# Feed-forward products of a token layer by pairs of groups, and the norm behind them begun by pairs

## What was changed

The first product takes two groups at once: eight matmuls of 512 columns, each into a bank of its own, instead of sixteen of 256; it waits until GpSimd has finished both groups. The Gelu goes bank by bank. The second product takes a pair of groups in four quarters (two halves of the hidden features, two sets of tokens), each quarter waiting for its own Gelu, with two matmuls for the two groups under each quarter's weights. The norm behind it (of the next layer, or the one after the last layer) has a mixed order: the variance of the first group stands ahead of the last quarter of the second pair, the spread of the first group ahead of the variance of the last. The squares of groups 0 to 2 are products on GpSimd; those of group 3 stay on ScalarE. The norm ahead of the feed-forward part stays as it was.

```diff
+        def pair_bank(g, i):
+            return ps[:, 512 * (4 * (g // 2) + i):512 * (4 * (g // 2) + i + 1)]
...
         @block.gpsimd
+            def square(l):
+                for g in range(G - 1):
+                    pool.wait_ge(s_x, (2 * l + 1) * G + g + 1)
+                    nc.gpsimd.tensor_tensor(part(sqT, g), part(xT, g), part(xT, g), ALU.mult).then_inc(s_sqp, 1)
...
         @block.scalar
-                for g in range(G):
-                    act.wait_ge(s_ff, l * G + g + 1)
-                    for c in range(2):
-                        nc.scalar.activation(part(gl, g, 4)[:, 2 * GW * c:2 * GW * (c + 1)].rearrange("p (a n) -> p a n", a=2),
-                                             bank(g, 0, 0, 1024).rearrange("p (a n) -> p a n", a=2)[:, :, GW * c:GW * (c + 1)],
-                                             ACT.Gelu, bias=wl[:, l, W_B1 + c:W_B1 + c + 1]).then_inc(s_gl, 1)
+                for g in (0, 2):
+                    for i in range(4):
+                        act.wait_ge(s_ff, 2 * G * l + 2 * g + i + 1)
+                        nc.scalar.activation(part(gl, g // 2, 8)[:, 2 * GW * i:2 * GW * (i + 1)], pair_bank(g, i),
+                                             ACT.Gelu, bias=wl[:, l, W_B1 + i // 2:W_B1 + i // 2 + 1]).then_inc(s_gl, 1)
+                preload(ACT.Sqrt)
+                deviation(2 * l + 2, s_var, s_ln, (0, 1))
+                square(2 * l + 2, (G - 1,))
+                deviation(2 * l + 2, s_var, s_ln, (2, 3))
...
         @block.vector
+            def norm_behind(l):
+                n = 2 * l + 2
+                for g in range(G - 1):
+                    reciprocal(n, g)
+                scale(n, 0)
+                reciprocal(n, G - 1)
+                for g in range(1, G):
+                    scale(n, g)
...
         @block.tensor
-                for g in range(G):
-                    pe.wait_ge(s_h, (2 * l + 1) * G + g + 1)
+                for g in (0, 2):
+                    pe.wait_ge(s_h, (2 * l + 1) * G + g + 2)
                     for c in range(2):
                         for par in range(2):
                             rows = slice(EMB * par, EMB * (par + 1))
-                            last = nc.tensor.matmul(bank(g, par, GW * c), w[rows, W_1 + P * c:W_1 + P * (c + 1)],
-                                                    part(hT, g)[rows, :], start=True, stop=True, tile_position=(EMB * par, 0))
-                    last.then_inc(s_ff, 1)
+                            nc.tensor.matmul(pair_bank(g, 2 * c + par), w[rows, W_1 + P * c:W_1 + P * (c + 1)],
+                                             hT[rows, GW * g:GW * (g + 2)], start=True, stop=True,
+                                             tile_position=(EMB * par, 0)).then_inc(s_ff, 1)
                 pe.wait_ge(s_wcen, 2 * l + 2)
-                for g in range(G):
-                    pe.wait_ge(s_gl, 2 * (l * G + g + 1))
+                n = 2 * l + 2
+                for g in (0, 2):
                     for c in range(2):
                         for par in range(2):
-                            last = nc.tensor.matmul(bank(g, 0)[EMB * par:EMB * (par + 1), :], w[:, W_2 + EMB * c:W_2 + EMB * (c + 1)],
-                                                    part(gl, g, 4)[:, GW * (2 * c + par):GW * (2 * c + par + 1)],
-                                                    start=c == 0, stop=c == 1)
-                    last.then_inc(s_ff2, 1)
+                            if g and c == 1 and par == 1:
+                                variance_of(n, 0)
+                            pe.wait_ge(s_gl, 2 * G * l + 2 * g + 2 * c + (2 if c == 0 else par + 1))
+                            for g2 in range(2):
+                                at = 2 * GW * (2 * c + par) + GW * g2
+                                last = nc.tensor.matmul(pair_bank(g, g2)[EMB * par:EMB * (par + 1), 0:GW],
+                                                        w[:, W_2 + EMB * c:W_2 + EMB * (c + 1)],
+                                                        part(gl, g // 2, 8)[:, at:at + GW], start=c == 0, stop=c == 1)
+                                if c == 1 and par == 1:
+                                    last.then_inc(s_ff2, 1)
+                for g in range(1, G - 1):
+                    variance_of(n, g)
+                spread_of(n, 0)
+                variance_of(n, G - 1)
+                for g in range(1, G):
+                    spread_of(n, g)
```

More of the change, by code:

```diff
@@ L1170, in part, with squares_by_act @@
             return a[:, k * GW * g:k * GW * (g + 1)]
+        def pair_bank(g, i):
+            return ps[:, 512 * (4 * (g // 2) + i):512 * (4 * (g // 2) + i + 1)]
+        def squares_by_act(n, g):
+            l = (n - 1) // 2
+            return g + 1 if n == 0 else (G + (G + 1) * l) + (g + 1 if n % 2 else G + 1)
         def stat(i, g):
@@ L1187, in token_kernel @@
         s_sq = sem("s_sq")
+        s_sqp = sem("s_sqp")
         s_var = sem("s_var")
@@ L1216, in token_kernel @@
         s_ff2 = sem("s_ff2")
[L1217 to L1221, removed]
         s_nT = sem("s_nT")
@@ L1321, in _ @@
                                                     ALU.mult).then_inc(s_qn, 1)
-            for g in range(G):
-                pool.wait_ge(s_x, (2 * DEPTH - 2) * G + g + 1)
-                nc.gpsimd.tensor_tensor(part(zb, g), part(xT, g), part(u0T, g), ALU.add).then_inc(s_zb, 1)
+                if l == DEPTH - 1:
+                    for g in range(G):
+                        pool.wait_ge(s_x, (2 * DEPTH - 2) * G + g + 1)
+                        nc.gpsimd.tensor_tensor(part(zb, g), part(xT, g), part(u0T, g), ALU.add).then_inc(s_zb, 1)
+                square(l)
         @block.scalar
@@ L1334, in _, with deviation @@
             act.wait_ge(s_tiny, 1)
-            def deviation(n, ready, done):
-                for g in range(G):
+            def deviation(n, ready, done, some=range(G)):
+                for g in some:
                     act.wait_ge(ready, n * G + g + 1)
@@ L1348, in preload, with square @@
                 nc.scalar.activation(tiny[:, 1 + loads[0]:2 + loads[0]], tiny[:, 0:1], f)
-            def square(l, which):
-                for g in range(G):
-                    n = 2 * l + which
+            def square(n, some=range(G)):
+                for g in some:
                     if n:
@@ L1359, in _ @@
             for l in range(DEPTH):
-                preload(ACT.Sqrt)
-                square(l, 0)
-                deviation(2 * l, s_var, s_ln)
+                if l == 0:
+                    preload(ACT.Sqrt)
+                    square(0)
+                    deviation(0, s_var, s_ln)
                 preload(ACT.Exp)
@@ L1382, in _ @@
                     nc.scalar.copy(part(oT, g), bank(g, 0)).then_inc(s_oT, 1)
-                square(l, 1)
+                square(2 * l + 1)
                 deviation(2 * l + 1, s_var, s_ln)
                 preload(ACT.Gelu)
-                for g in range(G):
-                    act.wait_ge(s_ff, l * G + g + 1)
-                    for c in range(2):
-                        nc.scalar.activation(part(gl, g, 4)[:, 2 * GW * c:2 * GW * (c + 1)].rearrange("p (a n) -> p a n", a=2),
-                                             bank(g, 0, 0, 1024).rearrange("p (a n) -> p a n", a=2)[:, :, GW * c:GW * (c + 1)],
-                                             ACT.Gelu, bias=wl[:, l, W_B1 + c:W_B1 + c + 1]).then_inc(s_gl, 1)
[L1392 to L1396, removed]
+                for g in (0, 2):
[3 more added lines that the diff above has]
+                                             ACT.Gelu, bias=wl[:, l, W_B1 + i // 2:W_B1 + i // 2 + 1]).then_inc(s_gl, 1)
+                preload(ACT.Sqrt)
+                deviation(2 * l + 2, s_var, s_ln, (0, 1))
+                square(2 * l + 2, (G - 1,))
+                deviation(2 * l + 2, s_var, s_ln, (2, 3))
             preload(ACT.Exp)
@@ L1451, in centre_layer, with reciprocal, scale @@
                     last.then_inc(s_wcen, 1)
-            def scaled(l, which):
+            def reciprocal(n, g):
+                dve.wait_ge(s_ln, n * G + g + 1)
+                nc.vector.reciprocal(rdev[:, GT * g:GT * (g + 1)], dev[:, GT * g:GT * (g + 1)]).then_inc(s_r, 1)
+            def scale(n, g):
+                dve.wait_ge(s_rb, n * G + g + 1)
+                if n == 2 * DEPTH:
+                    nc.vector.tensor_tensor(part(hT, g), part(xT, g), bank(g, 0), ALU.mult).then_inc(s_nT, 1)
+                else:
+                    nc.vector.tensor_tensor(part(h0T, g), part(xT if n else u0T, g), bank(g, 0), ALU.mult).then_inc(s_h0, 1)
@@ L1454, in scaled @@
+            def scaled(n):
                 for g in range(G):
-                    n = 2 * l + which
-                    dve.wait_ge(s_ln, n * G + g + 1)
-                    nc.vector.reciprocal(rdev[:, GT * g:GT * (g + 1)], dev[:, GT * g:GT * (g + 1)]).then_inc(s_r, 1)
+                    reciprocal(n, g)
                 for g in range(G):
```

(55 more changed lines are left out.)

## The computation

```python
def _forward(x, ...):                       # EMB, HEADS, DEPTH = 64, 8, 4; FF = 4 * EMB
    for i in range(DEPTH):
        h = _layernorm(x, ln1_g[i], ln1_b[i])
        x = x + _linear_attn(h, Wq[i], Wk[i], Wv[i], Wo[i], bo[i])
        h = _layernorm(x, ln2_g[i], ln2_b[i])
        x = x + (jax.nn.gelu(h @ W1[i] + b1[i], approximate=False) @ W2[i] + b2[i])
    return x
h = _L0_tok_ref(x, ...)
h = _layernorm(h + _L0_attn_ref(h, ...), axis=-1)
h = _layernorm(h + _L0_ffn_ref(h, ...), axis=-1)
```

## The kernel as it stood

| what | value |
|---|---|
| median of three runs | 791.68 us |
| profiled execution, its own time | 787.36 us |
| its span | 785.6 us |
| TensorE matmul busy | 637.4 us (81%) |
| VectorE busy | 558.0 us (71%) |
| ScalarE busy | 362.5 us (46%) |
| GpSimd busy | 60.5 us (8%) |
| mean granted TensorE clock, share of full speed | 0.925 |

### Profiler output for the unedited kernel

The page is one execution under the profiler, slowest core; times in us unless marked ns, Lnnn a source line. Parts: engine busy times, 40 slices in busy tenths (PEclk is TensorE's granted clock), DMA queues, the critical chain, the costliest instruction groups (busy, mean ns, idle before and its releaser), DMA issues. The chain is left out here.

```text
span 785.6 us, 25353 instructions
## 1 busy us (share of the span) xinstructions
PE 637.4 (81%) x11679; PEld 445.4 (57%) x11679; DVE 558.0 (71%) x874; ACT 362.5 (46%) x517; POOL 60.5 (8%) x106
## 2 busy tenths in 40 slices
PE   5989964766899936767999757888678899899997
PEld 3867751324777713337777513335427778788754
DVE  3568888994488879983688889978433876758453
ACT  0034559500144579000244567645133787766763
POOL 3100000002000000002000000020001221212200
PEclk9999997998799969996899979999797999899999
DMA  9200000006000000024000000040015000000001
GB/s 347 93 3 3 4 23 1 1 2 236 9 3 3 3 1 1 2 74 170 3 3 3 3 8 2 2 174 4 2 28 182 2 1 1 1 2 1 2 0 28
DMA packets 13922, 28.12 MB, mean 36 GB/s; under 512 B 5612, under 2 KB 6124, under 8 KB 13688
## 3 DMA queue, kind: packets, MB, share of 16 engines
q1 hardware_dynamic: 13528, 25.77, 9.3%
q10 hardware_dynamic: 288, 0.73, 0.3%
HBM read 25.44 MB, written 1.05 MB: 34 GB/s over the span
## 5 line engine op out<-in xcount | busy, mean ns | idle before, releaser
L461 ACT ACTIVATE V<-ps,wts 128x1024 f32<-128x1024 f32 x96 | 101.7, 1110 | 258.2 <-PE ps L926 258.2
L592 DVE BATCH_NORM_STATS2 stats<-V 128x6 f32<-128x512 f32 x192 | 117.7, 677 | 24.5 <-ACT V L461 24.5
L926 PE MATMUL ps<-tab,A 64*128 64x128 f32 x1536 | 104.3, 281 | 13.6 <-ACT V L461 7.8
L926 PEld LDWEIGHTS ps<-tab,A 64*128 64x128 f32 x1536 | 91.1, 187 | 37.4 <-issue 22.2
L534 DVE STREAM_TRANSPOSE A<-V 128x2048 f32<-128x2048 f32 x48 | 107.3, 2276 | 6.2 <-ACT V L440 6.2
L440 ACT ACTIVATE V<-V,small 128x2048 f32<-128x2048 f32 x48 | 96.1, 2083 | 3.8 <-DVE small L639 3.8
L801 PE MATMUL ps<-A,tab 128*128 128x384 f32 x192 | 70.0, 509 | 33.0 <-DVE A L541 33.0
L789 PE MATMUL ps<-A,tab 32*32 32x512 f32 x1536 | 60.9, 652 | 37.1 <-DVE A L534 37.1
L801 PEld LDWEIGHTS ps<-A,tab 128*128 128x128 f32 x192 | 35.1, 193 | 77.0 <-DVE A L541 61.2
L583 DVE STREAM_TRANSPOSE A<-ps 128x2048 f32<-128x2048 f32 (+1 forms) x27 | 55.6, 2072 | 24.9 <-PE ps L913 24.9
L541 DVE STREAM_TRANSPOSE A<-ps 128x1024 f32<-128x1024 f32 x48 | 56.5, 1217 | 11.5 <-PE ps L789 11.5
(11 more groups left out here) (256 smaller groups left out, 896.9 us busy)
## 6 DMA issues: line engine op xcount, KB each, us to landing
A<-in_modes SPq DMA_DIRECT2D x32, 384.0 KB, 7.4
r_ky<-in_modes SPq DMA_DIRECT2D x16, 384.0 KB, 5.8
wl<-in_layers SPq DMA_DIRECT2D x3, 452.0 KB, 4.8
V<-in_pixels SPq DMA_DIRECT2D x1, 1024.0 KB, 12.6
wm<-in_mixture SPq DMA_DIRECT2D x1, 874.5 KB, 6.3
tab<-in_table SPq DMA_DIRECT2D x1, 656.5 KB
A<-in_turned SPq DMA_DIRECT2D x1, 512.0 KB
tower_out<-A SPq DMA_DIRECT2D x4, 128.0 KB, 2.3
```

The costliest lines, as they stand in the source:

```text
L461: nc.scalar.activation(Vm[:, 2 * h:2 * h + 2, r, 512 * q:512 * (q + 1)], bank(half_of_u(q, r) + 2 * h, 2).rearrange("p (m n) -> p m n", m= ...
L592: last = nc.vector.bn_stats(stats[:, 16 * q + 4 * r + m, :], Vm[:, m, r, 512 * q:512 * (q + 1)])
L926: last = nc.tensor.matmul(ps[:, at:at + P], G[(2 * q + quad) % 4][rows, x:x + P], inv_y[rows, :], start=step < 2 and quad == 0, stop=step ...
```

## Forecast, written ahead of the run

TensorE was taken to bound the kernel between the feed-forward products and the next query product. Losses of 0.55 + 0.4 + 0.4 + 0.4 less 0.6 us gains gave 1.15 us per layer, 4.6 us in four: 796.0 us, between 789.5 and 802.5.

## Timing with the edit

The kernel now needs 0.76% more time.

The changed kernel took 795.52 us, the median of 20 runs, against 791.30 us of before, also 20; the ratio is 1.0076 with an interval of 1.0058 to 1.0094, that is 6.0 us (4.6 to 7.4) of 791.3 us.

The account below looks back on a forecast made before the run.

Parts of the forecast that it names:

- TensorE bounds the stage, with little to win: From the feed-forward products to the next query product: TensorE bounds, little more than its 0.46 us gap per layer winnable.
- The wait of the first product for a second group: Feed-forward's first product waits for two groups of GpSimd's affine, one more operation: 2.19 / 4 = 0.55 us.
- 512 columns per weight change nothing of the column work: First product: a weight held for 512 columns leaves the column work as it is.
- 0.4 us lost because the two halves of the output columns no longer alternate matmul by matmul in the second product: Second product: alternating halves were read as overlapping, 0.92 against 1.83 us for four matmuls; about 0.4 us lost without it.
- 0.4 us for the cut: Second product: its last quarter is cut off by the first group's variance, expected to lose about 0.4 us.
- 0.4 us for GpSimd's third square: Between last products and third group's variance: the square moved to GpSimd, some 0.4 us of it can't be hidden.
- 0.6 us of gains: Per layer: the 0.46 us TensorE gap and some overlap of the deviations with TensorE, together about 0.6 us.
- The 0.72 us that the prediction reads as a product on GpSimd: Third group's square: a 128x256 product on GpSimd was taken to last 0.72 us.
- The sum: Per layer: 0.55 + 0.4 + 0.4 + 0.4 - 0.6 = 1.15 us slower, 4.6 us in four layers.
- the rival way to a faster kernel: Feed-forward stage: denser TensorE work keeps the clock up, halves overlap, early variance hides the rest; about 788 us; faster 0.12.

## Afterwards

### Why the direction and the time came out as forecast, and which steps did not

**The main cause.** The changed kernel took 6.0 us more (ratio 1.0076, 1.0058 to 1.0094) because its feed-forward stage, from the norm's affine to the product behind the next norm, takes 13.94 us at full clock instead of 12.27 us: 1.67 us in each of four layers, 6.7 us in all. The larger part, 1.09 us, is the variance of the first group that was set into the second product ahead of its last quarter: with it alone put behind the product the stage took 12.85 us and the kernel 788.88 us, 0.9975 of before (0.9946 to 1.0004). The smaller part, 0.5 us, is that the first product waits for two groups: put back to single groups alone, the stage took 13.45 us; with both put back it took 12.34 us and the kernel 788.96 us, a ratio of 0.9998 (0.9964 to 1.0032).

**That TensorE bounds the stage, with little to win: the little held, the bound did not.** The chain of waits of the kernel before, third layer, at full clock (start us, us, engine, tile, line):

```profile
697.22 1.10 PE tps L1701 x8
...
698.34 4.73 ACT gl L1389 x8
...
703.09 1.28 ACT L1348
...
704.59 0.32 ACT sqT L1357
...
704.95 1.95 PE tps L1626 x16
```

From the first Gelu to the first square the end hung on ScalarE: eight Gelus, the load of the table for the root (L1348), the square. TensorE ran its second product behind the first without a gap and then stood idle for 0.46 us until that square was there, so the two engines nearly tie. In the changed kernel the chain goes through both products on TensorE, the variance set into the second, and then through the residual, GpSimd's square and the variance of the third group. With that variance put behind the product and the first product by single groups again, so with all the rest of the change, the stage was 0.08 us longer than before, not shorter.

**The wait of the first product for a second group, put at 0.55 us: held.** It measured 0.49 us when taken out of the changed kernel and 0.55 us when put alone into the one before. That 512 columns per weight change nothing of the column work held too: 3.70 against 3.72 us.

**0.4 us lost because the two halves of the output columns no longer alternate matmul by matmul in the second product: wrong.** Two matmuls on one half followed by two on the other took 3.72 us for the whole second product, against 3.67 us when they alternated one by one. So the overlap at the changes of half was enough. "TensorEngine Tiling (Array Packing)" of the Trainium skill says under "Key Properties" that different tiles of the array can load weights and multiply in parallel. The traces agree as long as matmuls of the two halves are adjacent in TensorE's order: eight instructions with the halves adjacent took 1.09 us of rows, four of one half alone 1.08 us.

**0.4 us for the cut, the variance of the first group ahead of the last quarter: the step that was mis-sized; it measured 1.09 us.** I had counted only the lost overlap, and that is 0.36 us of the path. What I left out is that the path to the next norm goes through the residual of the third group, its square on GpSimd and its variance. A variance ahead of the last products does not add work to TensorE, but it holds that residual up by 0.74 us, and TensorE, done with the other variances, waits for the square. About 0.54 us of that is the variance's own turn on TensorE; the rest is not split. With the variance a quarter earlier and the halves adjacent the residual began 9.24 us into the stage, with the variance behind the product 8.50 us, in the changed kernel 9.60 us. From that residual to its group's variance it is 1.2 us with the cut and without it, and 3.12 us from there to the query product, so the whole price of the cut is the delay of that residual.

**0.4 us for GpSimd's third square against 0.6 us of gains: a net of -0.2 us forecast, +0.03 us measured**, the 0.08 us that stay with both parts undone, less the 0.05 us of the longer product. The gain came in part: in that kernel the first variance began 3.66 us after the second product, against 4.14 us before (third layer, 700.81 to 704.95), so the gap is gone. But from there to the query product it took 4.42 us against 3.87 us. The wait for the third square is 0.24 us of these 0.55 us; the other 0.31 us lie in the variances and spreads in their mixed order, a cost that the prediction put at nothing, and that no run took apart. The 0.72 us that the prediction reads as a product on GpSimd belong to a sum of two tiles; the square took 0.61 us.

**The sum: too small.** 1.15 us per layer was forecast, 1.67 us measured. The errors of the terms cancel in part: 0.35 us too much for the order of the halves, 0.06 us too much for the wait, 0.69 us too little for the cut and 0.23 us too little for square and gains. The medians differ by 4.2 us (795.52 - 791.30), near the 4.6 us of the forecast; the ratio of all runs gives 6.0 us, and its interval begins at 4.6 us. That the forecast time came so near is in part luck.

**The clock: the rival way to a faster kernel did not come, and the clock's share stays open.** That way was that denser TensorE work keeps the clock up, the halves overlap as before and the early variance hides the rest. The halves did overlap, but the early variance cost 1.09 us, and the lower clock moved rather than went: the spreads of the second layer, 3.46 us before, ran at full clock, and 24 of the 32 instructions of those of the third took 2.76 us, where all had taken 1.90 us before. The ratio's 6.0 us and the 6.7 us at full clock agree within the interval; what lies between them, with the clock in it, is -2.1 to +0.7 us and may be nothing. Other kernels show that such an agreement cannot be counted on. The kernel before with the wait alone added lost 0.55 us per stage and yet took 0.9954 of the time (0.9934 to 0.9975), which is 5.8 us less than four such waits would give. In its profiled execution the stages and the attention between them ran at full clock from the second stage on, and the mean granted clock of its ten runs is 0.922 against 0.914 in 13 runs of before; how much of the 5.8 us that pays for is not shown. And with the early variance put behind the product the kernel gained some 8 us (0.9975 of before in place of 1.0076) where four times 1.09 us are 4.4 us. Why a kernel's lower clocks fall where they do is not settled by these runs; the split of the stage at full clock is.

### What to carry to other kernels

Before putting a small independent task into a bound engine's stream "to use it early", follow the last item of the stream through the other engines: the insert adds no work, but here it cost its time and more, since the chain behind the last item (residual, square, variance) ends the stage. Name the engine that bounds a stage from the chain of waits: a TensorE that is busy for 11.78 of 12.27 us still waited 0.46 us for ScalarE. Keep matmuls on the two column halves adjacent, and take no pair where one group would already keep the engine busy. When edits of half a microsecond are judged, compare stages at the same granted clock first and the total time second, and say so where the two disagree.

### What the runs showed of the hardware that was not expected

The order of two and two on the column halves costs almost nothing (3.72 against 3.67 us), but halves that are parted gain nothing from each other (1.08 us for four instructions, where eight with the halves adjacent took 1.09 us).

TensorE's granted clock is at one of two levels, and where the stretches at the lower one (1.2 in place of 2.4 GHz) fall differs between executions. In the kernel before, the spreads at the end of the stage took 1.90 us in the third layer, at the full clock, and 3.46 us in the second, in a stage with a mean of 0.88. One and the same kernel (the changed one, with the variance in the cut taken of older data), profiled twice, had a mean clock below 1.00 in three of its seven feed-forward and attention stretches and in five, and took 791.91 and 798.22 us, 2.9 us of the difference in the Fourier part. In the kernel with the variance a quarter earlier each layer looked like the one before it:

```profile
629.28:644.37 15.09, 13.87 (x110) 9.46 (x105) 7.87 (x24) 9.63 (x19) 5.31 (x10) 0.89 0.00 1
644.37:666.85 22.48, 20.89 (x172) 18.57 (x172) 17.46 (x60) 14.76 (x43) 3.41 (x6) 0.92 0.01 2
666.85:681.97 15.12, 13.90 (x110) 9.50 (x104) 5.75 (x18) 9.64 (x19) 5.31 (x10) 0.89 0.00 1
```

Every line is over a microsecond longer for it (22.48 us against 21.23 us for the attention at full clock; 2.75 us against 1.46 us for 24 instructions of the spreads), and the kernel took 799.59 us. "TensorE: Matmul & The Clock Gate" of the Trainium skill says in its Part 1 that the gate's window is free-running and doesn't start with the kernel. The two executions of one kernel, with the lower clock in other places, do not speak against that, but they ran on two chips and do not show it. What sets how many layers of a kernel meet the lower clock was not tried.
